# Triangle attention: x transposed straight from the loaded rows, group statistics from the transposed x

**Profiler page.** How to read it: one execution, slowest core, us unless ns; L and a number is a source line. 1 busy time by engine, 2 the same in 40 slices (tenths; PEclk the granted TensorE clock), 3 DMA queues, 4 the chain that set the end, 5 groups by cost and what they waited for, 6 DMA issues and landing times.

```text
span 660.7 us, 35030 instructions
## 1 busy us (share of the span) xinstructions
PE 612.7 (93%) x14164; PEld 405.3 (61%) x14164; DVE 544.2 (82%) x942; ACT 525.9 (80%) x954; POOL 394.3 (60%) x340
## 2 busy tenths in 40 slices
PE   2686579999999999999999999999999999999994
PEld 2463246666666666666666666666666666666663
DVE  3897628888888888888888888888888888888885
ACT  2588858887888888888888888888888888888882
POOL 1344425666666666666666666666666666666663
PEclk9988969999999999999999999999999999999998
DMA  5930021222222222222222222222222222222211
GB/s 166 329 96 13 0 61 39 66 60 76 71 66 65 66 66 71 71 71 61 65 65 71 71 71 70 57 66 70 71 71 70 65 61 66 71 71 71 65 55 43
DMA packets 56739, 47.94 MB, mean 73 GB/s; under 512 B 7104, under 2 KB 56704, under 8 KB 56704
## 3 DMA queue, kind: packets, MB, share of 16 engines
q1 hardware_dynamic: 56704, 47.48, 26.6%
HBM read 19.14 MB, written 9.44 MB: 43 GB/s over the span
## 4 chain that ended last, share of the span: by engine, by line
PE 85%; DVE 8%; ACT 2%; issue 2%; SPq 2%; DMA 1%; POOL 0%; ACTq 0%; DVEq 0%; POOLq 0%
PE ps L914 21%; PE ps L874 20%; PE ps L922 12%; PE ps L900 10%; PE ps L938 8%; PE ps L883 8%; PE ps L891 6%; DVE gn_part L582 4%; DVE x_all L630 2%; SPq L312 2%; DMA x_all<-in_x 1%; ACT x_sq L475 1%; DVE prob L683 0%; DVE den L695 0%; ACT L461 0%
## 5 line engine op out<-in xcount | busy, mean ns | idle before, releaser
L389 POOL TENSOR_TENSOR prob<-prob,ebias 128x768 f32<-128x768 f32 x192 | 271.6, 1415 | 208.3 <-ACT prob L519 204.3
L702 DVE RECIPROCAL rec<-den 128x192 f32<-128x192 f32 x192 | 257.5, 1342 | 0.0
L683 DVE SCALAR_TENSOR_TENSOR prob<-ps,mask_f,bias 128x768 f32<-128x768 f32 x192 | 156.3, 814 | 23.7 <-PE ps L874 20.2
L874 PE MATMUL ps<-qk 32*64 32x192 f32 (+1 forms) x3072 | 146.8, 349 | 1.3 <-DVE prob L683 1.1
L519 ACT ACTIVATE prob<-ps 128x768 f32<-128x768 f32 x192 | 126.3, 658 | 26.0 <-PE ps L938 24.7
L874 PEld LDWEIGHTS ps<-qk 32*64 32x64 f32 (+1 forms) x3072 | 84.6, 158 | 83.8 <-issue 82.2
L525 ACT ACTIVATE prob<-prob 128x768 f32<-128x768 f32 x192 | 130.8, 681 | 4.8 <-DVE prob L683 1.2
L914 PE MATMUL ps<-prob,v_keys 128*32 128x192 f32 x1536 | 100.0, 332 | 1.4 <-ACT v_keys L505 1.4
L382 POOL TENSOR_TENSOR o_gated<-o_sb,rec 128x384 f32<-128x384 f32 x96 | 97.0, 1010 | 5.5 <-DVE rec L702 5.5
L914 PE MATMUL ps<-prob,ones_e 128*32 128x192 f32 x1536 | 97.7, 326 | 0.0
L900 PE MATMUL ps<-x_dup,w_qk 64*128 64x384 f32 x384 | 81.2, 497 | 6.6 <-issue 5.6
(11 more groups left out here) (113 smaller groups left out, 597.7 us busy)
## 6 DMA issues: line engine op xcount, KB each, us to landing
x_dup<-x_all SPq DMA_DIRECT2D x192, 96.0 KB, 2.1
x_all<-in_x SPq DMA_DIRECT2D x6, 1536.0 KB, 13.3
x_nat<-in_x SPq DMA_DIRECT2D x96, 96.0 KB, 1.9
out<-o_out SPq DMA_DIRECT2D x96, 96.0 KB, 1.6
wv_in<-in_L_conv_w_v SPq DMA_DIRECT2D x2, 32.0 KB, 3.6
wg_in<-in_L_conv_w_g SPq DMA_DIRECT2D x2, 32.0 KB, 2.8
wq_sb<-in_L_conv_w_q SPq DMA_DIRECT2D x1, 32.0 KB, 7.1
wk_sb<-in_L_conv_w_k SPq DMA_DIRECT2D x1, 32.0 KB, 4.7
```

The lines of the kernel that those rows point to most:

```text
L389: pool.tensor_tensor(tile, tile, table, ALU.mult).then_inc(p_high, 1)
L683: dve.scalar_tensor_tensor(out=probs_of(par, heads, part), in0=scored(heads, part), scalar=mask_f[:, part:part + 1], in1=table, op0=ALU.mu ...
L702: dve.reciprocal(rec[:, par, r, :], den[:, r, :]).then_inc(rec_ok, 1)
L874: last = pe.matmul(dst, qk[rows, par, 1, r, keys], qk[rows, par, 0, r, :], start=True, stop=True, tile_position=(E * h, at))
```

**Timings so far.**

| what | value |
|---|---|
| median of 3 runs | 662.94 us (660.63 to 663.37) |
| profiled execution | 662.53 us, span 660.7 us |
| busy: PE, DVE, ACT, POOL | 612.7, 544.2, 525.9, 394.3 us |
| granted clock of PE, mean | 0.98 |
| transposes from x_stage, up to 58 us (PE, L758) | 26.8 us busy, 20.2 us idle before them |
| statistics (DVE, L582) | 31.0 us busy in 192 instructions |
| staging copies (ACT L419, POOL L367) | 12.4 and 12.2 us busy |
| flattens (ACT L424) | 19.4 us busy in 24 |
| x_all first normalised (DVE, L630) | begins at 56.74 us |

**Task.**

```python
def _gn(v, G=32, eps=1e-05):
    B_, H_, W_, C_ = v.shape
    g = v.reshape(B_, H_, W_, G, C_ // G)
    m = jnp.mean(g, axis=(1, 2, 4), keepdims=True)
    s = jnp.var(g, axis=(1, 2, 4), keepdims=True)
    return ((g - m) / jnp.sqrt(s + eps)).reshape(v.shape)

bias = jnp.einsum('bijd,dh->bhij', pairwise_repr, w_b)
q, k, v = (x @ w_q, x @ w_k, x @ w_v), split into 4 heads of 32
scores = jnp.einsum('brhie,brhje->brhij', q, k) * scale + bias[:, None]
attn = jax.nn.softmax(where(mask, scores, -1e9), axis=-1)
o = jnp.einsum('brhij,brhje->brhie', attn, v)
gates = jax.nn.sigmoid(x @ w_g + b_g)
return x + o * gates @ w_o        # x inside is _gn(x)
```

**Patch.** x is loaded in twelve blocks, one behind the other, and ScalarE issues the fourteen small transfers ahead of all its other work. The staging copies are gone: TensorE multiplies 64 columns of `x_all` as loaded (as weights, 128x64) with the identity, once for each of the two pairs of a duo, into the upper and the lower 64 rows of the PSUM tile. The flatten waits for the transposes alone. VectorE takes the statistics of each channel from the flattened `x_all`, one instruction of 384 elements a duo (48 in all). The mean and variance of a group are made with a 128x128 averaging matrix. ScalarE loads the table of the square root ahead of the flattens.

```diff
-    XBLK = 6
+    XBLK = 12
+    TURNS = DUOS // 2
+    TB = TURNS // XBLK
+    TURNS_W, TURNS_A, TURNS_P, TURNS_Q = 8, 12, 15, 18
...
-                if b == 1:
-                    for dst, src in loads:
-                        sp.dma_start(dst, src).then_inc(w_in, 16)
...
-            def stage_even(k, two):
-                after(pool, p_turned, 2 * k - 3)
-                apart(k)
-                pool.tensor_copy(x_stage[:, 2 * two, :, :, :], natural(2 * k)).then_inc(p_staged[0], 1)
...
-            def stage_odd(k, two):
-                after(act, p_turned, 2 * k - 2)
-                act.activation(x_stage[:, 2 * two + 1, :, :, :], natural(2 * k + 1), ACT.Copy).then_inc(p_staged[1], 1)
...
+            for dst, src in loads:
+                act.dma_start(dst, src).then_inc(w_in, 16)
+
+            def flatten(k):
+                act.wait_ge(p_turned, k + 1)
+                first = TURN + 2 * (k % 2)
+                act.activation(x_all[:, k * 4 * PAIR:(k + 1) * 4 * PAIR].rearrange("p (d n k) -> p d n k", d=2, k=K3),
                                bank[:, first:first + 2, 0:2 * N].rearrange("p d (k n) -> p d n k", k=K3),
                                ACT.Copy).then_inc(p_flat, 1)
...
+            act.activation(warm[:, :], ones_col[:, :], ACT.Sqrt)
+            for k in range(TURNS):
+                flatten(k)
...
-            def statistics(blocks):
-                for b in blocks:
-                    dve.wait_ge(x_in[b], 16)
-                    for g in range(GROUPS):
-                        last = dve.bn_stats(gn_part[:, g, b, :], x_groups[:, b * SLOTS:(b + 1) * SLOTS, g, :])
-                    last.then_inc(stats_ok, 1)
+            def statistics(turns):
+                for k in turns:
+                    dve.wait_ge(p_flat, k + 1)
+                    for d in (2 * k, 2 * k + 1):
+                        last = dve.bn_stats(gn_part[:, d, :], duo(d))
+                return last
...
+            means = gn_parts[:, :, 1]
+            dve.tensor_reduce(gn_sum[:, 0:1], means, AX, ALU.add).then_inc(gn_sum_ok, 1)
+            dve.wait_ge(gn_mm, 1)
+            chain(dve.tensor_copy(ch_mean[:, :], bank[:, 6, 0:1]))
+            chain(dve.tensor_scalar(gn_dev[:, :], means, ch_mean[:, 0:1], None, ALU.subtract))
+            chain(dve.tensor_tensor(gn_dev2[:, :], gn_dev[:, :], gn_dev[:, :], ALU.mult))
+            chain(dve.scalar_tensor_tensor(out=gn_dev[:, :], in0=gn_dev2[:, :], scalar=float(N),
+                                           in1=gn_parts[:, :, 2], op0=ALU.mult, op1=ALU.add))
+            dve.tensor_reduce(gn_sum[:, 1:2], gn_dev[:, :], AX, ALU.add).then_inc(gn_sum_ok, 1)
+            dve.wait_ge(gn_mm, 2)
+            dve.tensor_scalar(ch_var[:, :], bank[:, 6, 1:2], 1.0 / N, GN_EPS, ALU.mult, ALU.add).then_inc(gn_var_ok, 1)
...
-            def turn(dst, at, k):
-
-                return pe.transpose(dst, x_stage[:, at, k, :, :].rearrange("p d c -> p (d c)"), ident[:, :])
...
+            def turn_duos(k):
+
+                if k % TB == 0:
+                    pe.wait_ge(x_in[k // TB], 16)
+                after(pe, p_flat, k - 1)
+                for two in range(2):
                     for c in range(K3):
-                        last = turn(bank[:, TURN + 2 * two + par, c * P:(c + 1) * P], 2 * two + par, c)
-                    last.then_inc(p_turned, 1)
+                        for j in range(2):
+                            rows = slice(C * j, C * (j + 1))
+                            first = (4 * k + 2 * two + j) * PAIR + c * C
+                            last = pe.matmul(bank[rows, TURN + 2 * (k % 2) + two, c * P:(c + 1) * P],
+                                             x_all[:, first:first + C], ident[:, :], start=True, stop=True,
+                                             tile_position=(0, C * j))
+                last.then_inc(p_turned, 1)
```

More of the change, by code:

```diff
@@ L36, in triangle_attention @@
     SAFE = 82.0
-    XBLK = 6
+    XBLK = 12
     NBLK = NP // XBLK
-    DB = DUOS // XBLK
+    TURNS = DUOS // 2
+    TB = TURNS // XBLK
+    TURNS_W, TURNS_A, TURNS_P, TURNS_Q = 8, 12, 15, 18
     BLOCKS, DEPTH = 3, E // (2 * H)
-    SLOTS = NBLK * K3
     BN = 6
@@ L46, in triangle_attention @@
     LOADS = 14
-    CONSTS = 9
-    assert XBLK == 6 and DB % 4 == 0 and DUOS % DEEP == 0
+    CONSTS = 8
+    assert TURNS == TB * XBLK and DUOS % DEEP == 0
     assert HE == P and 2 * C == P and JB * 2 == P and H == 4 and NP % 2 == 0 and CG == 2
@@ L82, in triangle_attention @@
         squares_all = sb("squares_all", [P, 3 * H + 2 * HE])
-        ones_mean = sb("ones_mean", [P, P])
-        ones_var = sb("ones_var", [P, 1])
+        ones_col = sb("ones_col", [P, 1])
+        half_sum = sb("half_sum", [P, C])
+        same = sb("same", [P, GROUPS])
+        group_mean = sb("group_mean", [P, 2, GROUPS, CG])
         ones_slots = sb("ones_slots", [P, 2 * E - 2], BF16)
[L86 to L92, removed]
+        gn_part = sb("gn_part", [P, DUOS, BN])
+        gn_sum = sb("gn_sum", [P, 2])
+        gn_dev = sb("gn_dev", [P, 2 * DUOS])
+        gn_dev2 = sb("gn_dev2", [P, 2 * DUOS])
         ch_mean = sb("ch_mean", [P, 1])
@@ L104, in triangle_attention @@
         flag = sb("flag", [P, 1], I32)
-        x_stage = sb("x_stage", [P, 4, K3, 2, C])
         waited = sb("waited", [P, WAITED])
@@ L173, in duo @@
             return x_all[:, bass.ds(d * 2 * PAIR, 2 * PAIR)]
-        def turned(chunks):
-            return chunks.rearrange("p (k r n) -> p r n k", k=K3, r=2)
         def x_rows(n, pairs):
@@ L184, in triangle_attention @@
         out_rows = out[0].rearrange("a b c -> (a b) c").rearrange("(n p k) c -> n p (k c)", p=P, k=K3)
-        x_groups = x_all[:, :].rearrange("p (s g c) -> p s g c", g=GROUPS, c=CG)
-        gn_parts = gn_part[:, :, :, :].rearrange("p g b (e s) -> p g (b e) s", e=2)
+        gn_parts = gn_part[:, :, :].rearrange("p d (e s) -> p (d e) s", e=2)
         x_in = [sem(f"x_in{b}") for b in range(XBLK)]
@@ L203, in triangle_attention @@
         gn_sum_ok = sem("gn_sum_ok")
-        gn_mean_mm = sem("gn_mean_mm")
-        gn_m2_ok = sem("gn_m2_ok")
-        gn_ch_mm = sem("gn_ch_mm")
+        gn_mm = sem("gn_mm")
         gn_var_ok = sem("gn_var_ok")
         gn_std_ok = sem("gn_std_ok")
-        p_staged = [sem(f"p_staged{par}") for par in range(2)]
         p_turned = sem("p_turned")
         p_flat = sem("p_flat")
-        stats_ok = sem("stats_ok")
+        same_ok = sem("same_ok")
         p_norm = sem("p_norm")
@@ L257, in runs @@
             return not isinstance(q, int) or 0 <= q < NP
[L259 to L268, removed]
         def duo_pair(g, half):
@@ L273, in duo_pair @@
             return x_all[:, :].rearrange("p (d w) -> p d w", w=2 * PAIR)[:, first:first + DEPTH + 1:DEPTH, :]
-        def natural(d):
-            return duo(d).rearrange("p (j k c) -> p k j c", j=2, k=K3)
         FIRST, STEADY, LAST = -2, 8, NP - 4
@@ L347, in _ @@
             pool.memset(ident[:, :], 0.0).then_inc(zeroed, 1)
-            pool.memset(ones_mean[:, :], 1.0 / (P * 2 * XBLK)).then_inc(consts, 1)
-            pool.memset(ones_var[:, :], 1.0 / (P * 2 * XBLK * SLOTS)).then_inc(consts, 1)
+            pool.memset(ones_col[:, :], 1.0).then_inc(consts, 1)
             pool.memset(squares[:, 0:H], 0.0).then_inc(consts, 1)
@@ L360, in apart @@
                     c = next(columns)
-                    pool.tensor_tensor(waited[:, c:c + 1], ones_var[:, :], ones_var[:, :], ALU.mult)
-            def stage_even(k, two):
-                after(pool, p_turned, 2 * k - 3)
-                apart(k)
-                pool.tensor_copy(x_stage[:, 2 * two, :, :, :], natural(2 * k)).then_inc(p_staged[0], 1)
-            for b in range(XBLK):
-                pool.wait_ge(x_in[b], 16)
-                block_duos(pool, b, stage_even)
+                    pool.tensor_tensor(waited[:, c:c + 1], ones_col[:, :], ones_col[:, :], ALU.mult)
             pool.wait_ge(squares_ok, 4)
@@ L415, in _ @@
         def _(act):
-            def stage_odd(k, two):
-                after(act, p_turned, 2 * k - 2)
-                act.activation(x_stage[:, 2 * two + 1, :, :, :], natural(2 * k + 1), ACT.Copy).then_inc(p_staged[1], 1)
[L421 to L424, removed]
+            loads = [(wq_sb[:, :], w_q), (wk_sb[:, :], w_k), (w_qk[C:P, :], w_k), (wv_in[0:C, :], w_v), (wv_in[C:P, :], w_v),
+                     (wg_in[0:C, :], w_g), (wg_in[C:P, :], w_g), (wo_sb[:, :], w_o),
+                     (bg_sb[:, :], b_g.rearrange("(p a) -> p a", a=1))]
+            keys = mask.rearrange("a (p b) -> p (a b)", b=1)
+            loads += [(wb_in[0:C, 0, :], w_b), (wb_in[C:P, 1, :], w_b)]
+            loads += [(mask_u8[:, 0:1], keys[0:P, :]), (mask_u8[0:JB, 1:2], keys[P:N, :]), (mask_u8[JB:P, 1:2], keys[P:N, :])]
+            for dst, src in loads:
[4 more added lines that the diff above has]
+                act.activation(x_all[:, k * 4 * PAIR:(k + 1) * 4 * PAIR].rearrange("p (d n k) -> p d n k", d=2, k=K3),
```

(108 more changed lines are left out.)

**After the run.** New time over old: 0.9919, so faster.

The changed kernel takes 656.59 us (median of 12 runs, 654.08 to 659.51), the kernel before 662.46 us (median of 12 runs, 660.34 to 663.76). The ratio is 0.9919, with a 95% interval of 0.9901 to 0.9938: about 0.8% faster.

A forecast was written before the change was run, and what follows sets the result against it. Head bound by VectorE's statistics after a late second block, then TensorE: start 11.5 us, 22 turns 30 us, weight products 3.5 us, last step 7 us, normalising near 53 instead of 56.7 us; with slack 4.5 us off, 658.5 us (651 to 666).

The forecast's parts named there:

- the statistics leave the path and TensorE becomes the pace: Head: VectorE's statistics on rows as loaded, 128 of 0.16 us in 20.54 us, leave the path; TensorE sets the pace.
- a turn of TensorE: Head: 12 matmuls, 24 records of 128 columns in two column parts, about 1.35 us a turn.
- third turn starts: Head: needs the first flatten; ScalarE, after fourteen issues at 0.6 us and a table load, is free at about 11.5 us.
- weight products among the turns: Head, TensorE: weight products add some 3.5 us to the 30 us of 22 turns.
- two statistics: Head, VectorE: two statistics of 384 elements cost at most 1.3 us, about as much as a turn.
- last flatten ends: End of the head's turns: after 22 turns and the weight products, near 46 us.
- from there to normalising: Behind the last flatten: last statistics, smaller combining chain without the table load, and the scale, about 7 us.
- x first normalised: End of the head: normalising starts near 53 us instead of 56.7.
- off the kernel's time: Whole kernel: 4.5 us off, taken with some slack in the estimates, giving 658.5 us.
- slack: Whole kernel: unspecified slack in the estimates, cited when taking 4.5 us off.
- The way to the other side: Head: ScalarE's issues stall, 1.5 us each, first flatten near 23 us, normalising near 64, kernel 670 us; slower overall 0.17.
- The second way: Head: TensorE at half its clock in the turns, same effect as stalled issues, 670 us; no separate chance given.

**Why the prediction was right.**

The forecast was 658.5 us (651 to 666), faster; 656.59 us was measured, 5.9 us less than before instead of 4.5.

**What the time came from.** A turn is here the work on four pairs of image rows: twelve products of TensorE, one flatten of ScalarE, two statistics of VectorE; the head has 24. Moving the fourteen small transfers from the engine that loads x to ScalarE is the main cause, and shown from both sides. Made alone in the kernel before, it gave 656.69 us (ratio 0.9911, 0.9882 to 0.9940), as much as the whole change (0.9919, 0.9901 to 0.9938). With the small transfers put back on the loading engine in the changed kernel, it took 661.79 us (0.9992, 0.9977 to 1.0007). There x was first normalised 5.4 us later than in the changed kernel: 3.4 us because the second block was late, and 2.0 us because TensorE's clock fell while it waited 4.74 us for that block. Before, VectorE stood 5.70 us waiting for the second block of x, which was issued only at 11.79 us, behind the small ones; with the small ones moved alone it waited 0.35 us, and x was first normalised 4.7 us earlier. The Trainium skill, "DMA: Bandwidth & Descriptors", section "Issuing engines are not separate DMA queues", says that starting transfers on several engines saves only the sequencer's time to start them, usually small beside the transfer. The traces agree with the first half: from 20 us on x streams at about 326 GB/s, in the kernel before as in the one after. They do not with the second: the fourteen starts, mostly about 0.6 us each, put the second block off to 11.79 us, and taking them off that engine was worth 5 us.

**The rest cancels.** The prediction said that the statistics leave the path and TensorE becomes the pace. It does: with a third of the products of each turn done twice, a turn took 1.75 us instead of 1.31 and the kernel 665.93 us (one run). But 1.31 us a turn is no faster than the old statistics, 5.2 us for a block of four turns, or 1.30 us. The prediction never set these two paces side by side, and so it listed a step as a gain that was none. Against the kernel that has only the small transfers moved, the changed one ends its statistics 4.0 us later (46.46 against 42.46 us): TensorE starts its third turn only at 11.6 us and does the weight products, 3.9 us, within the same queue. Then it needs 5.0 us less for the last step (4.5 instead of 9.5 us). The sum is 0.9 us at the first normalisation, and nothing that shows in the kernel's time.

**The terms of the sum.**

| term | forecast | measured |
|---|---|---|
| a turn of TensorE | 1.35 us | 1.31 us |
| third turn starts | 11.5 us | 11.61 us |
| weight products among the turns | 3.5 us | 3.9 us |
| two statistics | at most 1.3 us | 1.02 us |
| last flatten ends | 46 us | 45.4 us |
| from there to normalising | 7 us | 5.7 us |
| x first normalised | 53 us | 51.09 us |
| earlier than before, there | 3.7 us | 5.65 us |
| off the kernel's time | 4.5 us | 5.9 us |

The turn was read from products of 128 columns in two row parts in the loop, and held for two column parts. The weight products are what the flattens on either side of them lie further apart than 1.31 us. The term that was mis-sized is the time from the last flatten to normalising, 7 us for 5.7. The sum gave 3.7 us at the first normalisation; the forecast of 4.5 us had 0.8 us of slack on top for which no row was named, and that it pointed the right way was luck.

The prediction was right that the load of the square root's table leaves this step, and it named the smaller operands; it did not name the flatten that stood ahead of the load. In the kernel before:

```profile
52.51 0.15 DVE L617 TENSOR_SCALAR ch_var<-ps 128x1 f32<-128x1 f32 x1
53.21 0.81 ACT L424 ACTIVATE x_all<-ps 128x768 f32<-128x768 f32 x1 [1.45 <-PE ps L758]
...
54.04 1.28 ACT L461 ACT_TABLE_LOAD   x1
55.34 0.20 ACT L461 ACTIVATE ch_std<-ch_var 128x1 f32<-128x1 f32 x1
```

The variance was ready at 52.66 us and the root at 55.54 us, because a flatten that waited for TensorE stood between them, and the load behind it. After, no flatten is left, and 0.23 us pass. The activation that loads the table early has no part in this: with it left out the changed kernel took 656.47 us, and the load came at 45.41 us, right behind the last flatten, hidden in a wait. The other 2.4 us of the 5.0, from the first reduction to the variance, went with the smaller operands, 96 columns instead of 384, and two copies less. The Trainium skill, "ScalarE: Activation LUTs", section "What ACT_TABLE_LOAD costs", gives about 1283 ns for a load and 1380 ns more for a drain, 2.66 us in all. The loads here take 1.28 us; no further 1.38 us appear, since with the small transfers moved alone the flatten ends at 49.29 us, the load starts at 49.31 us and the root at 50.61 us. The measurement decides.

**The way to the other side.** The prediction feared that ScalarE's issues would stall like the large ones, or that TensorE would run its turns at half clock, for some 670 us. Neither came: fourteen issues took 8.5 us, though most of their data landed about 6 us after the issue. The granted clock stayed at its upper level through the turns. The second way was mis-sized: by the prediction's own figures, half the clock in 22 turns of 1.35 us would have cost some 30 us, not the 11 us that lie between 658.5 and 670.

**What to carry to other kernels.**

Before a stage is rebuilt, ask what starts it late: here a few small transfers ahead of a large one on the issuing engine cost 5 us, the rebuilt stage brought nothing measurable beside them, and moving them is an edit of a few lines. (Issuing them from the same engine behind the blocks of x was not tried.) Compare the old pace and the new one per unit of work (here 1.30 and 1.31 us a turn) before counting a removed wait as a gain. And read the step behind a stage by an in-order engine's queue: a square root of 0.2 us was there only 2.9 us after its input, because a flatten and the load of its table stood ahead of it.

**What the runs showed of the hardware.**

Two single executions with nearly the same head can differ by more than half the effect. The changed kernel without the activation that loads the square root's table early was profiled at a span of 653.2 us, the changed one at 656.6 us, though x was first normalised at 50.88 and 51.09 us. The difference comes behind 80 us, when TensorE starts the loop at its lower level (1.2 GHz) after an idle stretch of 5.6 us. Windows of 4 us: length, busy time of PE, PEld, DVE, ACT and POOL with the number of instructions, then the granted clock, the DMA share and GB/s; first the kernel without the early load, then the changed one:

```profile
82.00:86.00 4.00, 2.86 (x38) 1.76 (x38) 1.22 (x2) 2.53 (x4) 0.99 (x1) 0.75 0.00 0
86.00:90.00 4.00, 4.00 (x88) 2.71 (x92) 1.44 (x2) 3.86 (x7) 2.38 (x3) 1.00 0.31 76
```

```profile
82.00:86.00 4.00, 2.86 (x36) 1.49 (x32) 1.02 (x1) 2.20 (x3) 0.66 (x1) 0.50 0.00 0
86.00:90.00 4.00, 4.00 (x40) 2.60 (x28) 0.62 (x1) 2.84 (x6) 2.11 (x2) 0.50 0.10 25
```

In one run the clock is back at 1.00 by 86 us, in the other still at 0.50 until 90 us. From the loop's first product to its first product with v it is 10.0 us (78.08 to 88.11) in the first and 12.6 us (78.42 to 90.99) in the second. The moment at which the clock rises thus moves between executions of nearly the same program. The runs do not show what decides it. That it makes up the spread of 654 to 660 us of the changed kernel is likely, but not shown: of its twelve runs the four slowest (658.31 to 659.51 us) have a mean granted clock of 0.975 to 0.979 and the seven fastest 0.980 to 0.981, but the one between them, 657.39 us, has 0.983, and the thirteen runs of the kernel before show no such order (0.965 at 661.15 us, 0.983 at 663.37 us).

The first two turns of the changed kernel ran slowly in a way that the granted clock does not show. Their 48 matmul records took 4.59 us with a mean of 375 ns each, against 273 ns for those at 14 to 19 us, and the granted clock reads 1.00 for both. It cost nothing, as ScalarE was free only at 10.67 us: without the early table load the first two turns took 4.28 us, and the third turn started at 11.60 us all the same.
